# Relation passes of a graph network in lots of eight PSUM units

**Trace summary.** One profiled execution on the slowest core, in us unless ns is written; L12 is line 12 of the kernel. 1 busy time (PEld: TensorE's weight loads), 2 busy tenths in 40 slices (PEclk: granted clock), 3 DMA queues, 4 the chain that ended last, 5 costly groups with the idle time before them and its releaser, 6 DMA issues. The chain is left out here.

```text
span 7620.5 us, 67264 instructions
## 1 busy us (share of the span) xinstructions
PE 4458.6 (59%) x17004; PEld 2859.6 (38%) x17004; DVE 3593.0 (47%) x9196; ACT 1512.2 (20%) x5199; POOL 5203.1 (68%) x5611
## 2 busy tenths in 40 slices
PE   5004006556657777786555555777777786755554
PEld 2001004444435555544344332333325663333333
DVE  7002004444446776663333335555557785354455
ACT  0000001111124444320000004222225783000000
POOL 4777767777777777705777753777776881477775
PEclk7557558877789999998777767999999998877776
DMA  3002002222246777734333345777777884333333
GB/s 109 3 3 72 3 25 105 105 105 105 105 160 210 214 212 212 183 120 146 105 105 105 105 83 119 220 220 220 220 204 224 273 268 138 122 105 105 105 105 96
DMA packets 422536, 1037.58 MB, mean 136 GB/s; under 512 B 159993, under 2 KB 188189, under 8 KB 415516
## 3 DMA queue, kind: packets, MB, share of 16 engines
q0 software_dynamic: 223616, 552.46, 25.6%
q1 hardware_dynamic: 198556, 480.95, 19.7%
HBM read 716.74 MB, written 316.30 MB: 136 GB/s over the span
## 5 line engine op out<-in xcount | busy, mean ns | idle before, releaser
L932 POOL DMA_INDIRECT rel_rows<-relation_rows,g_rec x1640 | 1555.6, 949 | 897.5 <-issue 478.9
L944 PE MATMUL rel_sums<-rel_rows,rel_hot 128*128 128x256 f32 x3280 | 1191.8, 526 | 905.1 <-DMA rel_rows<-relation_rows,g_rec 905.0
L944 PEld LDWEIGHTS rel_sums<-rel_rows,rel_hot 128*128 128x128 f32 x3280 | 815.7, 260 | 1281.4 <-DMA rel_rows<-relation_rows,g_rec 1134.0
L971 DVE TENSOR_TENSOR g_acc<-rel_sums,g_acc 128x256 f32 x1224 | 519.0, 424 | 1236.8 <-PE rel_sums L944 842.8
L1896 POOL DMA_INDIRECT nmax_rows<-messages,g_rec x832 | 786.9, 946 | 375.6 <-issue 252.8
L605 POOL DMA_INDIRECT records_by_dst<-sort_ring_rec,sort_ring_place x784 | 776.0, 990 | 316.9 <-issue 238.1
L768 POOL DMA_INDIRECT rows_by_src<-spread_rows,g_rec x832 | 803.3, 965 | 271.7 <-issue 252.9
L834 POOL DMA_INDIRECT both_rows<-batch_normed,g_rec x832 | 789.3, 949 | 253.8 <-issue 252.9
L1944 DVE TENSOR_TENSOR g_big<-nmax_short,g_big 128x512 f32 x832 | 575.5, 692 | 477.1 <-PE nmax_short L1917 433.1
L1917 PE MATMUL nmax_short<-nmax_rows,g_ident_b 128*128 128x512 bf16 x2496 | 701.2, 391 | 0.0
L856 PE MATMUL both_sums<-both_rows,both_hot 128*128 128x257 f32 x1664 | 423.7, 398 | 272.5 <-issue 259.4
(11 more groups left out here) (438 smaller groups left out, 5740.8 us busy)
## 6 DMA issues: line engine op xcount, KB each, us to landing
kept_rows<-nmax_rows SPq DMA_DIRECT2D x208, 536.0 KB, 3.3
g_big<-kept_rows SPq DMA_DIRECT2D x208, 536.0 KB, 4.7
both_out_rows<-rows_by_src SPq DMA_DIRECT2D x202, 520.0 KB, 3.7
att_local_row<-local_of_edge SPq DMA_DIRECT2D x52, 512.0 KB
rel_rows<-relation_rows,g_rec POOLq DMA_INDIRECT x1640, 2.7
relation_rows<-mix_table SPq DMA_DIRECT2D x25, 1024.0 KB, 3.9
relation_rows<-fin_table SPq DMA_DIRECT2D x25, 1024.0 KB, 3.9
rows_by_src<-spread_rows,g_rec POOLq DMA_INDIRECT x832, 2.4
```

What stands on the lines that cost most here:

```text
L932: pool.indirect_dma_start(rows[:, slot(n).start + q, 0:words], None, table, bass.IndirectOffsetOnAxis(ap=g.numbers[k][:, n * GRP + q, word ...
L944: last = nc.tensor.matmul(sums[:, unit % slots, 0:width], hot[:, j, :], rows[:, j, :], start=of == 0, stop=of == GRAIN[k] - 1)
L971: nc.vector.tensor_tensor(at, sums[:, unit % slots, 0:width], at, ALU.add).then_inc(added, 1)
```

**Timings so far.**

| what | before |
|---|---|
| median of 3 runs | 7619.53 us (7619.53 to 7623.4) |
| the profiled execution's own time | 7622.33 us |
| its span in the trace | 7620.5 us |
| GpSimd (POOL) busy | 5203.1 us, 68% |
| TensorE (PE) busy | 4458.6 us, 59% |
| VectorE (DVE) busy | 3593.0 us, 47% |
| gathers of the two passes (L932) | 1640, 1555.6 us busy |
| matmuls of the two passes (L944) | 3280, 1191.8 us busy |
| adds of the two passes (L971) | 1224, 519.0 us busy |
| one-hot builds of the two passes (L954) | 1640 |

**Task.**

```python
# second layer (L1)
t = jnp.einsum('nd,rdo->rno', h, weight)
msg = t[etype, src]
agg = jax.ops.segment_sum(msg, dst, num_segments=h.shape[0])
return jax.nn.relu(agg + bias)
...
# fourth layer (L3)
xt = jnp.einsum('ni,rio->rno', x, weight)
messages = xt[edge_type, col]
out = jax.ops.segment_sum(messages, row, num_segments=num_nodes)
return jax.nn.relu(out + bias)
```

**Modification.** The passes go in lots of eight PSUM units: 16 chunks in the first pass, 8 in the second. Each engine waits once and signals once per lot. The ring holds 48 chunks in place of 32 (3 lots of 16, 6 lots of 8), and its rows lie in the big buffer, which is free in these stages, in place of an allocation of their own. VectorE waited on its own signal in front of every add and now has a drain there; it signals once per lot. It reads the tile numbers of 16 units ahead of the wait on TensorE.

```diff
--- before.py
+++ after.py
@@ -905,14 +905,15 @@
 
 def aggregate(nc, g, tag, k, table, words, word, end, acc):
 
-    width = words
-    ring = 2 * RING
-    body, groups, per = ring * GRP, CHUNKS[k] // GRP, GRP // GRAIN[k]
-    ahead, slots = ring - 2, 16
+    width, units, slots = words, 8, 16
+    grain, held = GRAIN[k], 48
+    size = units * grain
+    batches, ring = CHUNKS[k] // size, held // size
+    ahead = ring - 1
     with ExitStack() as ctx:
         m = Mem(nc, ctx, tag)
-        rows = m.sb("rows", [P, body, width])
-        hot = m.sb("hot", [P, body, P])
+        rows = g.big[:, 0:held * width].rearrange("p (c d) -> p c d", d=width)
+        hot = m.sb("hot", [P, held, P])
         sums = m.ps("sums", [P, slots, 8 * 512 // slots])
         hot_ready = m.sem("hot_ready")
         summed = m.sem("summed")
@@ -920,29 +921,26 @@
         landed = [m.sem(f"landed_{r}") for r in range(ring)]
         block = ctx.enter_context(nc.Block())
 
-        def slot(n):
-            return slice(n % ring * GRP, (n % ring + 1) * GRP)
-
         @block.gpsimd
         def _(pool):
-            for n in range(groups):
+            for n in range(batches):
                 if n >= ring:
                     pool.wait_ge(summed, n - ring + 1)
-                for q in range(GRP):
-                    pool.indirect_dma_start(rows[:, slot(n).start + q, 0:words], None, table, bass.IndirectOffsetOnAxis(
-                        ap=g.numbers[k][:, n * GRP + q, word:word + 1], axis=0)).then_inc(landed[n % ring], 16)
+                for q in range(size):
+                    pool.indirect_dma_start(rows[:, n % ring * size + q, :], None, table, bass.IndirectOffsetOnAxis(
+                        ap=g.numbers[k][:, n * size + q, word:word + 1], axis=0)).then_inc(landed[n % ring], 16)
 
         @block.tensor
         def _(pe):
-            for n in range(groups):
-                pe.wait_ge(landed[n % ring], n // ring * (16 * GRP) + 16 * GRP)
+            for n in range(batches):
                 pe.wait_ge(hot_ready, n + 1)
-                for q in range(GRP):
-                    j, unit, of = n % ring * GRP + q, n * per + q // GRAIN[k], q % GRAIN[k]
-                    if of == 0 and unit % 2 == 0 and unit >= slots:
-                        pe.wait_ge(added, unit - slots + 2)
+                if n >= 2:
+                    pe.wait_ge(added, n - 1)
+                pe.wait_ge(landed[n % ring], (n // ring + 1) * (16 * size))
+                for q in range(size):
+                    j, unit, of = n % ring * size + q, n * units + q // grain, q % grain
                     last = nc.tensor.matmul(sums[:, unit % slots, 0:width], hot[:, j, :], rows[:, j, :],
-                                            start=of == 0, stop=of == GRAIN[k] - 1)
+                                            start=of == 0, stop=of == grain - 1)
                 last.then_inc(summed, 1)
 
         @block.vector
@@ -950,26 +948,27 @@
             def build(n):
                 if n >= ring:
                     dve.wait_ge(summed, n - ring + 1)
-                for q in range(GRP):
-                    last = nc.vector.tensor_scalar(hot[:, slot(n).start + q, :], g.iota[:, 0:P],
-                                                   g.rec[k][:, n * GRP + q, end:end + 1], None, ALU.is_equal)
+                for q in range(size):
+                    last = nc.vector.tensor_scalar(hot[:, n % ring * size + q, :], g.iota[:, 0:P],
+                                                   g.rec[k][:, n * size + q, end:end + 1], None, ALU.is_equal)
                 last.then_inc(hot_ready, 1)
 
             tiles = []
             for n in range(ahead):
                 build(n)
-            for n in range(groups):
-                if n + ahead < groups:
+            for n in range(batches):
+                if n + ahead < batches:
                     build(n + ahead)
+                if n % 2 == 0:
+                    tiles[:] = tiles_of(nc, mybir.EngineType.DVE, g, k, n * units)
                 dve.wait_ge(summed, n + 1)
-                for unit in range(n * per, (n + 1) * per):
-                    if unit % 16 == 0:
-                        tiles[:] = tiles_of(nc, mybir.EngineType.DVE, g, k, unit)
+                for unit in range(n * units, (n + 1) * units):
                     if unit:
-                        dve.wait_ge(added, unit)
+                        nc.vector.drain()
                     at = acc[:, bass.ds(tiles[unit % 16], 1), 0:width].rearrange("p t d -> p (t d)")
-                    nc.vector.tensor_tensor(at, sums[:, unit % slots, 0:width], at, ALU.add).then_inc(added, 1)
-            dve.wait_ge(added, groups * per)
+                    last = nc.vector.tensor_tensor(at, sums[:, unit % slots, 0:width], at, ALU.add)
+                last.then_inc(added, 1)
+            dve.wait_ge(added, batches)
 
 
 class Vector:
```

**Forecast.** The prediction took GpSimd's gathers to set the pace in both passes. About 17 us more at the two pass ends, less 2 us on GpSimd, gave 7635 us, 8 times in 10 between 7622 and 7645.

**Outcome.** Change in run time: +0.27%.

The changed kernel takes 7640.53 us (median of 13 runs, 7637.6 to 7645.85), the kernel before 7619.71 us in the same comparison (7618.71 to 7625.51): 20.8 us more, a ratio of 1.0027 with a 95% interval of 1.0019 to 1.0036. It is slower by 0.27%, and the interval reaches down to 0.19%, just under the 0.2% that the prediction counted as no change. The profiled execution took 7636.34 us, its span is 7634.6 us.

What follows compares the result with a forecast made beforehand.

Steps and rivals of the forecast that it cites:

- GpSimd's gathers set the pace, and saving waits elsewhere brings nothing: Both passes: gathers of 948 ns, about 0.30 us apart, cost 1.25 us a chunk; TensorE and VectorE have room.
- The coarse lot delays the end of each pass: End of each pass: last lot of 16 or 8 chunks, not 4, adds 14.5 and 5.9 us; about 17 us taken.
- the matmul term: TensorE's last lot of each pass: 15.1 and 7.6 us at the lower clock, where four chunks take 3.78 us.
- the 4.2 us allowed: VectorE's adds of the last lot: 4.2 us in each pass, where two took 0.99 us and four 2.12 us.
- GpSimd saves 1 to 3 us a pass without its waits: GpSimd in both passes: dropping its semaphore waits saves 1 to 3 us a pass, 2 us in the forecast sum.
- The rival at 7624 us: Pass ends and GpSimd: clock rises at once, ends cost 9 us, GpSimd saves 5 us; within 0.2%, an outcome given 0.46.

**Why the prediction was right, and which terms were off.**

The main cause is the coarse end of each pass. A lot is begun only when its last gather has landed, and the next stage only when the lot's last sum is added. About 14 us of the 17 to 21 us that the change costs (13.9 us in the traces of before and after) are work behind the last landing that used to be done while gathers still landed. With only the end of the old kernel made coarse it was 13.1 us slower than the kernel before; with only the last lot of each pass handed on in pieces of four chunks, the change was 6.0 us slower than the kernel before; with VectorE's one-hot builds in quarters between its adds as well, 0.4 us; with the builds in quarters and the ends left coarse, 15.2 us. The interval of each of these ratios is about 0.09% either way, 7 us.

- **GpSimd's gathers set the pace, and saving waits elsewhere brings nothing.** This held. One gather starts every 1.25 us in both traces, and TensorE's 119 us less of busy time in the passes did not move the end. VectorE's adds with a drain between them start 0.59 us apart, where those with a wait on their own signal took 2.12 us for four, 0.57 us apart: no gain there either. The Trainium skill ("VectorE: DVE Perf Modes", The DRAIN you can't avoid) measures that signals between VectorE operations cost nothing extra. No run here leaves out both the signal and the drain, so that is not tested; what the trace shows is that an add with signal and wait, 0.57 us, was no dearer than one with a drain, 0.59 us.
- **The coarse lot delays the end of each pass.** This held, and it is the mechanism that decided. The prediction took about 17 us for the two ends, up to 20 us with TensorE's lower clock throughout; the traces show 13.9 us: 5.5 us more of matmuls and 3.6 us more of adds in the first pass, 2.6 and 2.5 us in the second, where the last lot began 0.3 us sooner after the last gather. What was mis-sized is the matmul term. The last lot of the first pass, sixteen chunks, took 9.24 us, not the 15.1 of the lower clock, nor the half of it at full clock: the granted clock was 0.50 (1.2 GHz) when the burst began and 1.00 (2.4 GHz) from about 4545 us on. The four chunks that ended the pass before ran at 0.50 throughout. The start of that last lot did not move: 14.1 us after the last gather's start in both. The eight adds cost a little more than the 4.2 us allowed: 4.75 us from the last matmul to the end of the last add, in both passes.
- **GpSimd saves 1 to 3 us a pass without its waits.** This term had the wrong sign, and nothing in the rows stood behind its size: GpSimd's waits on TensorE were no longer than its gap without a wait. The gathers of the two passes took 4.7 us more (9.2 us in a second trace of the changed kernel, about 5 of them because every gather of that execution was 3 ns longer). What was overlooked is VectorE's side: the one-hot builds now come 16 (or 8) in a row, and gathers that fall into such a stretch take 1.01 to 1.07 us in place of 0.95. The time above the median of its own trace, summed over the gathers that overlap builds, went from 4.7 to 9.6 us; with the builds in quarters it was 3.3 us, with long builds alone in the old kernel 7.6 us. So the traces show the effect in both directions. In whole kernel times long builds cost the old kernel 2.1 us, and putting them in quarters took 5.6 us off the change with its last lots in pieces of four (6.0 to 0.4 us over before); the intervals of all three include zero, so the times alone do not prove it.
- **The Trainium skill on this.** "SBUF — State Buffer", SBUF: two separate sides, says that GpSimd, which writes the descriptors of the DMAs it issues, and VectorE share a pair of ports to SBUF, held exclusively by a VectorE operation in a 2-port mode, so that such an operation keeps GpSimd from writing descriptors. "VectorE: DVE Perf Modes", Mode 2×_2P, counts float32 `tensor_scalar` between SBUF tensors among those operations. The direction agrees with the trace. The size is small: the two gathers inside a stretch of 3.28 us of builds were longer by 0.06 and 0.12 us, so they were not kept waiting for the stretch as a whole. No run here isolates the port.
- **The time.** 7635 us was forecast, 15 us over before, with a chance of 0.49 for slower by over 0.2% and 0.46 for no change; 20.8 us was measured first and 17.2 us in a second comparison. Two misses partly cancel, and that much of the nearness is luck: the ends 3 us too dear, the gathers 7 us too cheap (4.7 us more, not 2 us less). The rival at 7624 us, a clock that rises at once so that the ends cost 9 us, together with 5 us saved on GpSimd, fell on both counts.

What stays open: why the last gathers of a pass land late (13 us behind GpSimd in the first). It lies with the transfers and not with GpSimd: between 4500 and 4520 us of the kernel before, GpSimd issued 16 gathers as in any other 20 us, while the DMA engines were busy for 0.91 of the time and moved 78 GB/s, where from 4440 to 4460 us they moved 105 GB/s at 0.36. So in that last stretch the landings set the pace, no longer GpSimd. Chunks of padding stand at the end of a pass and may all fetch one row; that was not tried. Open too is the rest of the gathers' lengthening: the changed kernel with long builds shows 9.5 to 9.9 us of it in three traces, the old kernel with equally long builds 7.6 us in its only one.

**What to carry to other kernels.**

The size of a hand-over does not matter in the middle of a stage whose pace another engine sets, but at its end the whole last lot lies behind the last arrival: count the work of one lot, on every engine behind the slow one, once per stage. A coarser lot is to be bought with a finer last one; here that took back 14.8 us (with the builds already in quarters), and the waits saved were worth nothing that could be seen. When the work of an engine off the path is bunched, look at what the bunches do to the engine that sets the pace.

**What the runs showed of the hardware.**

Indirect DMAs on GpSimd, 0.946 us each at the median and 0.30 us apart, took up to 1.07 us while VectorE ran 16 float32 comparisons of 128x128 in a row (kernel after; 1.09 us in a second trace of it), and stayed at 0.96 us or below wherever they overlapped no such comparison, in the traces of before and after.

TensorE entered a burst of 32 float32 matmul instructions at a granted clock of 0.50 after 17.77 us without work and left it at 1.00, so the burst took 9.24 us where eight instructions at 0.50 took 3.78 us. In the kernel before, with idle gaps of only 2.6 to 3.0 us, the last four groups of eight took 3.78 us each as well.

Indirect gathers of 128 rows of 1 KB moved 105 GB/s at a DMA share of 0.36 in the middle of the pass and 78 GB/s at a share of 0.91 in its last 20 us of issuing; the cause is not known.
